# First cross attention with 32-row score tiles and steps by pairs of query tiles; router with its first rows copied ahead of the second norm

## The edit

Cross attention 0: `Kd` keeps two heads' columns (128) in place of eight heads' (512), masked by the parity of the head. A score product reads 32 partitions (two heads) of q and of `Kd` and writes 128 columns, group g into bank g, so that four products with different row groups follow each other; one step covers two query tiles and all four banks 0-3. The plan is by pairs: scores, exp of both, sums of both, with the side steps placed between; `exp` and `sums` become steps of their own. The mix reads its transposed tiles in the new order of heads. The next stage's norm is taken in steps over the last two batch rows. Router: in the front the first rows' copy comes before the second norm, and the first logits before the second rows.

```diff
--- before.py
+++ after.py
@@ -1050,9 +1050,9 @@
...
 
-            NC, J = D // P, P // HD
+            NC = D // P
             tile = tiles_of(lanes[0])
-            w = {"wq": tile(DC, D), "wk": tile(DC, D), "wv": tile(DC, D), "wo": tile(NC, D), "kmask": tile(J * SC),
+            w = {"wq": tile(DC, D), "wk": tile(DC, D), "wv": tile(DC, D), "wo": tile(NC, D), "kmask": tile(2 * SC),
                  "bq": tile(NC), "bk": tile(NC), "bv": tile(D), "bo": tile(D), "ctx": tile(D)}
@@ -1065,7 +1065,7 @@
...
             NC = D // P
-            J = P // HD
+            G = P // 32
             HC = H // 2
@@ -1075,7 +1075,7 @@
...
                 ctxT = sb(st, tag + "ctxT", [P, DC, P])
-                Kd = [sb(st, f"{tag}Kd{i}", [P, NC, J * SC]) for i in range(2)]
+                Kd = [sb(st, f"{tag}Kd{i}", [P, NC, 2 * SC]) for i in range(2)]
                 Vd = [sb(st, f"{tag}Vd{i}", [P, HC, 2 * HD]) for i in range(2)]
@@ -1113,34 +1113,42 @@
...
                     side("values", 0)
-                    for n in range(4 * B + 10):
-                        b, t = n // 4, n % 4
-                        if b < B:
-                            step("scores", b, t, unit_no=n % 2)
-                        if t == 0 and b + 2 < B:
-                            step("stats", b + 2)
-                        if b == B - 2:
-                            step(("next_stats", "next_apply")[t % 2], t // 2)
-                        if 0 <= n - 3 < 4 * B:
-                            side("turn", (n - 3) // 4, (n - 3) % 4)
-                        if b + 1 < B:
-                            if t == 0:
+                    for b in range(B + 1):
+                        for t in (0, 2):
+                            n = 4 * b + t
+                            if n >= 3:
+                                side("turn", (n - 3) // 4, (n - 3) % 4)
+                            if b < B:
+                                step("scores", b, t)
+                            if t == 0 and b + 1 < B:
                                 side("rows", b + 1)
-                            elif t == 1:
+                            if t == 2 and b:
+                                side("mix", b - 1)
+                            if 2 <= n < 4 * B + 2:
+                                side("turn", (n - 2) // 4, (n - 2) % 4)
+                            if b < B:
+                                step("exp", b, t)
+                            if t == 0 and b + 1 < B:
                                 side("context", b + 1)
+                            if b < B:
+                                step("exp", b, t + 1)
+                            if t == 0 and b + 1 < B:
                                 side("queries", b + 1)
-                            elif t == 2:
+                            if b < B:
+                                step("sums", b, t)
+                            if t == 0 and b + 2 < B:
+                                step("stats", b + 2)
+                            if t == 0 and b + 1 < B:
                                 side("keys", b + 1)
-                                if b + 2 < B:
-                                    step("ctx_load", b + 2)
-                        if t == 2 and 0 <= b - 1 < B:
-                            side("mix", b - 1)
-                        if t == 2 and b + 2 < B:
-                            step("apply", b + 2)
-                        if b + 1 < B and t == 3:
-                            side("values", b + 1)
-                        if t == 0 and 0 <= b - 2 < B:
-                            side("out", b - 2)
+                            if t == 2 and b + 1 < B:
+                                side("values", b + 1)
+                            if t == 2 and b:
+                                side("out", b - 1)
+                            if t == 2 and b + 2 < B:
+                                step("ctx_load", b + 2)
+                                step("apply", b + 2)
+                            if b in (B - 2, B - 1):
+                                step(("next_stats", "next_apply")[t // 2], b - B + 2)
 
@@ -1210,7 +1218,7 @@
...
                                                         op=ALU.add).then_inc(C["bias_done"], 1)
-                            elif kind == "scores":
+                            elif kind == "exp":
                                 b, t = arg
@@ -1275,11 +1283,14 @@
...
                                     pe.wait_ge(C["k_done"], b + 1)
-                                take(u, C["shift_done"], n)
-                                for c in range(NC):
-                                    last = nc.tensor.matmul(unit(u)[:, c * J * SC:(c + 1) * J * SC],
-                                                            qT[b % 2][:, c, t * P:(t + 1) * P], Kd[b % 2][:, c, :],
-                                                            start=True, stop=True)
+                                take("scores", C["shift_done"], 2 * n)
+                                for i in range(2):
+                                    for c in range(NC):
+                                        for g in range(G):
+                                            rows, at = slice(32 * g, 32 * g + 32), (2 * i + c) * 2 * SC
+                                            last = nc.tensor.matmul(ps[:, g, at:at + 2 * SC],
+                                                                    qT[b % 2][rows, c, (t + i) * P:(t + i + 1) * P],
+                                                                    Kd[b % 2][rows, c, :], start=True, stop=True)
                                 last.then_inc(C["s_ready"], 1)
@@ -1296,8 +1307,8 @@
...
                                     last = nc.tensor.matmul(
-                                        ps[32 * (c % 4):32 * (c % 4) + 32, 2 * u + c // 4, :], Vd[b % 2][:, c, :], PT[:, c, :],
-                                        start=True, stop=True)
+                                        ps[32 * (c % 4):32 * (c % 4) + 32, 2 * u + c // 4, :], Vd[b % 2][:, c, :],
+                                        PT[:, 2 * (c % 4) + c // 4, :], start=True, stop=True)
                                 last.then_inc(C["mix_ready"], 1)
@@ -1307,7 +1318,7 @@
...
                                 last.then_inc(C["out_ready"], 1)
-                        pe.wait_ge(*reader[0])
+                        pe.wait_ge(*reader["scores"])
                         keep_warm(0, 10)
@@ -1321,12 +1332,9 @@
...
 
-                        waiting = []
                         for kind, arg, n, u in steps:
-                            if kind == "scores":
-                                waiting.append(n)
-                                if n <= 3:
-                                    exp_of(waiting.pop())
+                            if kind == "exp":
+                                exp_of(n)
                             elif kind == "apply":
@@ -1357,8 +1365,6 @@
...
                                                      ACT.Copy).then_inc(C["pT_done"], 1)
-                                if waiting:
-                                    exp_of(waiting.pop())
                             elif kind == "mix":
@@ -1418,9 +1424,9 @@
...
                                     last = nc.vector.scalar_tensor_tensor(
-                                        out=Kd[b % 2][:, c, :].rearrange("p (j n) -> p j n", j=J),
-                                        in0=unit(u)[:, c * SC:(c + 1) * SC].rearrange("p (o n) -> p o n", o=1).broadcast_to([P, J, SC]),
-                                        scalar=bk[:, c:c + 1], in1=kmask[:].rearrange("p (j n) -> p j n", j=J),
+                                        out=Kd[b % 2][:, c, :].rearrange("p (j n) -> p j n", j=2),
+                                        in0=unit(u)[:, c * SC:(c + 1) * SC].rearrange("p (o n) -> p o n", o=1).broadcast_to([P, 2, SC]),
+                                        scalar=bk[:, c:c + 1], in1=kmask[:].rearrange("p (j n) -> p j n", j=2),
                                         op0=ALU.add, op1=ALU.mult)
@@ -1437,15 +1443,17 @@
...
                                 dve.wait_ge(C["s_ready"], n)
-                                sc = unit(u).rearrange("p (h n) -> p h n", n=SC)
-                                link(nc.vector.reduce_max(top[:, t, :], sc, AX.X))
-                                nc.vector.tensor_tensor(
-                                    Pq[:, t, :, :], sc, top[:, t, :].rearrange("p (h o) -> p h o", o=1).broadcast_to([P, H, SC]),
-                                    ALU.subtract).then_inc(C["shift_done"], 1)
-                                if n > 1:
-                                    sums(n - 1)
-                                if n == 4 * B:
-                                    sums(n)
+                                for i in range(2):
+                                    sc = ps[:, 0:G, i * 4 * SC:(i + 1) * 4 * SC].rearrange("p g (k n) -> p g k n", n=SC)
```

(13 more changed lines are left out.)

## The program it belongs to

```python
# cross attention 0: B=8, L=512, S=64, D=256, H=16 heads, E=16 a head
q = (Q @ Wq + bq).reshape(B, L, H, E)
k = (K @ Wk + bk).reshape(B, S, H, E)
v = (V @ Wv + bv).reshape(B, S, H, E)
scores = jnp.einsum('blhe,bshe->bhls', q, k)
A = jax.nn.softmax(scale * scores, axis=-1)
out = jnp.einsum('bhls,bshd->blhd', A, v).reshape(B, L, H * E)
return out @ We + be
# router and expert part of layer 0
xn2 = _ln(x, ln2_g, ln2_b)
xt = xn2.reshape(b * s, d)
probs = jax.nn.softmax(xt @ gate_w, axis=-1)
rm = jax.nn.gelu(xt @ rW1 + rb1, approximate=False) @ rW2 + rb2
coef = jax.nn.softmax(xt @ coef_w + coef_b, axis=-1)
```

## Baseline

| what | us |
|---|---|
| median of 3 runs | 3004.82 |
| profiled execution, span | 3006.3 |
| TensorE / VectorE / ScalarE / GpSimd busy over the span | 2775.5 / 1564.8 / 1098.0 / 618.6 |
| cross attention 0: first score product to end of last `out` product | 498.99 to 702.62 |
| VectorE's reduce_max of a score tile (L1441), mean of 32 | 1.218 |
| its subtraction (L1442), mean of 32 | 1.224 |
| its reduce_sum (L1382), mean of 32 | 1.206 |
| VectorE's wait for GpSimd's rstd of the next stage, at 668.26 | 3.33 |
| the same at 652.97, for the norm of its other copy | 3.45 |
| router: first transposes start, loop's first hidden product | 1250.21, 1276.63 |

### Profiler output for the unedited kernel

How to read it: one execution, slowest core, us unless ns; L and a number is a source line. 1 busy time by engine, 2 the same in 40 slices (tenths; PEclk the granted TensorE clock), 3 DMA queues, 4 the chain that set the end, 5 groups by cost and what they waited for, 6 DMA issues and landing times. The chain is left out here.

```text
span 3006.3 us, 39221 instructions
## 1 busy us (share of the span) xinstructions
PE 2775.5 (92%) x15306; PEld 1624.4 (54%) x15306; DVE 1564.8 (52%) x2590; ACT 1098.0 (37%) x1439; POOL 618.6 (21%) x786
## 2 busy tenths in 40 slices
PE   6999998987899998699989999899999899999999
PEld 3444544553233322366668888445555567776555
DVE  4667775876788888433111111277776454452322
ACT  2444444542555655312112222144444434331110
POOL 1333434441123221100400000212110122220000
PEclk8899999999999999799999999989999999999999
DMA  6424421200011111210135555425343100000000
GB/s 88 51 36 55 68 30 38 59 18 29 29 52 52 60 37 37 66 56 14 56 110 184 185 184 189 61 37 68 40 68 42 45 3 23 12 0 8 14 14 21
DMA packets 150861, 168.27 MB, mean 56 GB/s; under 512 B 25692, under 2 KB 137692, under 8 KB 150684
## 3 DMA queue, kind: packets, MB, share of 16 engines
q1 hardware_dynamic: 145800, 151.79, 22.7%
q0 software_dynamic: 4912, 14.42, 1.5%
HBM read 85.93 MB, written 24.90 MB: 37 GB/s over the span
## 5 line engine op out<-in xcount | busy, mean ns | idle before, releaser
L1005 DVE TENSOR_REDUCE a1Mx<-ps 128x2 f32<-128x1024 f32 x256 | 306.4, 1211 | 47.4 <-PE ps L794 42.9
L881 ACT ACTIVATE a1Pt<-ps 128x1024 f32<-128x1024 f32 x256 | 256.6, 1022 | 161.3 <-PE ps L772 161.1
L1005 DVE TENSOR_REDUCE a0Mx<-ps 128x4 f32<-128x512 f32 (+2 forms) x192 | 197.5, 1039 | 90.9 <-PE ps L754 89.6
L1005 DVE TENSOR_REDUCE a2Mx<-ps 128x4 f32<-128x512 f32 (+2 forms) x192 | 197.3, 1040 | 71.8 <-PE ps L754 71.6
L840 PE MATMUL ps<-xnT,lane 128*128 128x512 f32 x384 | 194.5, 633 | 15.5 <-DVE a0parts L1026 4.9
L881 ACT ACTIVATE a0Pt<-ps 128x1024 f32<-128x1024 f32 (+1 forms) x192 | 164.0, 879 | 114.1 <-PE ps L777 112.7
L881 ACT ACTIVATE a2Pt<-ps 128x1024 f32<-128x1024 f32 (+1 forms) x192 | 164.1, 880 | 105.3 <-PE ps L754 105.3
L2399 ACT ACTIVATE e_hT<-ps,e_b 128x256 f32<-128x256 f32 x184 | 77.1, 470 | 290.1 <-PE ps L2362 290.1
L754 PE MATMUL ps<-mask_q,identb 128*128 128x128 bf16 (+2 forms) x704 | 177.2, 252 | 0.0
L2371 PE MATMUL ps<-e_w,e_hT 128*128 128x256 f32 x736 | 165.0, 382 | 11.7 <-ACT e_hT L2399 11.7
L2362 PE MATMUL ps<-e_xsT,e_w 128*128 128x256 f32 x736 | 164.4, 382 | 2.6 <-DMA e_w<-L_ffn_W 2.6
(11 more groups left out here) (326 smaller groups left out, 5035.0 us busy)
## 6 DMA issues: line engine op xcount, KB each, us to landing
e_w<-L_ffn_W SPq DMA_DIRECT2D x46, 1024.0 KB, 7.5
a0Q<-a0parts SPq DMA_DIRECT2D x64, 128.0 KB, 4.2
a0K<-a0parts SPq DMA_DIRECT2D x64, 128.0 KB, 5.8
a1Q<-a1parts SPq DMA_DIRECT2D x128, 64.0 KB, 2.6
a1K<-a1parts SPq DMA_DIRECT2D x128, 64.0 KB, 2.6
a2Q<-a2parts SPq DMA_DIRECT2D x64, 128.0 KB, 4.2
a2K<-a2parts SPq DMA_DIRECT2D x64, 128.0 KB, 5.7
sorted_rows<-x0zeros SPq DMA_DIRECT2D x8, 768.0 KB, 4.0
```

The lines of the kernel that those rows point to most:

```text
L881: nc.scalar.activation(to[:, hs[0]:hs[-1] + 1, 0:w], unit_view(bank, len(hs), w), ACT.Exp, scale=1.0 / math.sqrt(HD)).then_inc(A["exp_done ...
L1005: nc.vector.reduce_max(cols, unit_view(bank, len(hs), w), AX.X).then_inc(A["max_done"], 1)
```

## Expected

TensorE was taken to set the pace in cross attention 0, VectorE after the change. 3004.8 less 20 (six full rows), 4 (last two rows) and 6.5 (router) gave about 2975 us; prediction 2976, range 2964 to 2996.

## Measured

The edit saved 1.1% of the run time.

The changed kernel took 2963.56 us (median of 4 runs, 2958.23 to 2973.38) against 3002.97 (2998.3 to 3008.43) for the kernel before; the ratio is 0.9891, 95% interval 0.9864 to 0.9917, which is 33 us less (25 to 41), worked out as (1 - ratio) x 3002.97. The forecast was 2976, range 2964 to 2996, so 29 us less; carried over by the ratio, the 3004.82 us of the kernel before become 2972 us.

What follows compares the result with a forecast made beforehand.

Steps and rivals of the forecast that it cites:

- Row strips overlap as column strips do: Cross attention 0 scores: four 32-row strips overlap, so a tile's scores fall from 1.9 to about 1 us.
- VectorE then binds, 20.6 us a batch row: Cross attention 0: TensorE needs about 20 us a row, so VectorE sets the pace at 20.6, waits of about 1.3 included.
- 20 us in six full rows, 4 in the last two: Cross attention 0: 3.7 us less per full row, about 20 after a slower start; about 4 more from vanished norm waits.
- Router, 6.5 us: Router front: copies and first logits move into and beside VectorE's 9.71 us wait for the second rows, saving about 6.5 us.
- The strongest way to the other side: Cross attention 0 scores: row strips don't overlap, 4.2 us a pair, plus single-buffer waits; about 3020 us; chance of slower 0.05.

## Looking back

### Why the direction and the size were right, and where the steps were not

**Main cause.** TensorE's score products in cross attention 0 are four times as many and short, and those of different 32-row strips overlap, loads and products: 32 passes in 1.17 us for two query tiles, where the full array took 1.88 us for one. Ordering the same 32 passes strip by strip, nothing else, made them 2.82 us and took the gain away (2991.9 us, ratio to before 0.9995, against 0.9891 for the whole change), though the router's new front, 8 us by itself, stayed in. As a strip's products also write one PSUM bank, the runs do not tell whether it is the change of strip or of bank that lets neighbours overlap. The Trainium skill, "TensorEngine Tiling (Array Packing)", Key Properties, says that tiles run weight loads and matmuls in parallel, and "TensorE: Matmul & The Clock Gate", Part 3, that a load overlaps matmuls in flight only when the row group differs. The traces agree that different strips overlap: the covered time of 512 loads is 17.0 us with the strips in turn and 45.5 us strip by strip. They do not bear out the "only": 512 loads of 199 ns are 102 us end to end, so in one strip they overlap as well, and they lie within the 48.7 us that the products cover.

**"Row strips overlap as column strips do": right, undersized.** A tile's scores were put at about 1 us, since 16 weight loads would hold them; no run shows such a floor. They took 0.59 us, as the loads overlap across strips as well.

**"VectorE then binds, 20.6 us a batch row": wrong.** It takes 21.06 us, and both engines are busy for 90% of it. VectorE's own work is 18.9 us of that, near the 19.2 forecast; its waits are 2.2 us, not 1.3. The bound is a chain through both: VectorE frees a shared unit, TensorE transposes and makes scores, VectorE reduces them. Adding 1.65 us of TensorE time to each of a row's two pairs lengthened the row by 3.21 us, nearly one for one; had VectorE bound, TensorE's idle 10% would have swallowed part of it.

**"20 us in six full rows, 4 in the last two": wrong split, right sum by luck.** The forecast for the six rows was 7.8 us too high, that for the last two 8.7 too low. Of the eight batch rows, 0 to 5 gave 12.2 us (137.2 to 125.0), rows 6, 7 and the end 12.7 (66.4 to 53.7). The six rows gave less since a steady row gains 3.3 us, not 3.7, and the first two gain nothing (39.9 to 40.8); the granted clock was 0.92 there against 1.00 before, and the new order was the slower one there in the other kernels too (46.5 with full-array products in the new order, 35.8 with strips in the old one). The last two gave three times the forecast. The reason given there, VectorE's two waits of 3.4 us for GpSimd's rstd, was tested alone, with the norm spread out and nothing else changed: the waits vanished, the two steps that had waited took 2.88 us each instead of 1.38, the stretch shrank by only 2.3 us, and the kernel took the same time (ratio 0.9999). The new order with full-array products took 58.8 us there, and strips in the old order 65.5, so most of this part comes from the order by pairs; which step of it was not separated.

**The strips gain alone, the order only with them.** Strips in the old order: 14 us less (2983.4 us, interval 8 to 21). The new order with full-array products: nothing gained (3000.7 us, ratio 1.0015), even with the router's new front in it; a row took 25.49 us and VectorE waited 3.43 us for a pair's scores, which have one buffer there instead of two. Strips and order together, with the router as before, 20 us less (2975.1 us, interval 13 to 28). By the times the 6 us that the order adds are within the noise; the traces have them, the stage taking 230.0 us with strips in the old order and 218.4 with both, 3.4 us of which the granted clock took ahead of the first scores.

**Router, 6.5 us: right.** The front shrank by 7.2 us, and the reordering alone made the kernel 8 us faster (interval 1 to 14): copies and logits moved into a wait for a load. VectorE meets a new wait of 3.47 us for a row load in the loop, where TensorE's products hide most of it (the loop took 244.6 us instead of 243.2).

**What was not the change.** The two profiled executions differ by 50 us, more than any cause of it: 12 us lie in attention 0, whose code is the same. The kernel before with only the next stage's norm spread out, whose code there is untouched too, had it 11.6 us shorter as well, and was no faster over 10 runs. What differs is the granted clock: in the windows from 200 to 225, 425 to 450 and 475 to 500 us it was 0.80, 0.80 and 0.73 in the kernel before and 1.00, 0.99 and 1.00 in that one, and laid side by side product by product the two traces come apart by 5, 4 and 3 us there. The same low clock at the start of the cross attention (first q products in 6.03 us, against 3.65) accounts for another 3 us of the stage. What remains, 25 us in the stage and 7 in the router, meets the 33 us of the ratio.

**The strongest way to the other side** was that strips do not overlap, at 0.13 us a pass, 4.2 us a pair, with the scores in one buffer. The strip-by-strip order is the nearest that was run: its passes still took only 0.088 us each, its row 24.27 us, as before the change. What 0.13 us a pass would have cost no run shows.

### What to carry to other kernels

Where the contraction is 16 deep, as here, try products on 32-row strips in place of a block-diagonal full-array product, and let neighbouring instructions go round the strips; the same products strip by strip gained nothing here. Before naming the engine that binds after a change, follow one period of the chain: two engines at 90% may wait for each other, and then time added to one of them counts nearly in full (3.21 of 3.30 us a row here). Set two profiled executions side by side stage by stage, and take what an untouched stage moved off the account before explaining the total.

### What the runs showed of the hardware that was not expected

- Weight loads of different 32-row strips overlap: 32 passes of 32 rows and 128 streamed columns in 1.17 us, 0.037 us a pass, though each load is shown as 199 ns. In one strip the overlap is smaller, 0.088 us a pass.
- VectorE's subtract and multiply of four 128x256 blocks took 1.38 us alone and 2.60 (changed kernel) or 2.88 us (norm spread out) where GpSimd multiplied a 128x1024 block at the same time, and 1.98 us where the two ran together for 0.9 us: VectorE's wait for GpSimd had kept the two apart, and taking it away was paid back in duration. That the one causes the other was seen in these cases only, not tested by itself. The changed kernel's timeline:

```profile
647.37 3.76 POOL L1224 TENSOR_TENSOR x0Pq<-x0Pq,x0rs 128x1024 f32<-128x1024 f32 x2 [4.13 <-DVE x0rs L1389]
...
649.65 2.60 DVE L1418 TENSOR_SCALAR xn<-kept,mv,rstd 128x256 f32<-128x256 f32 x4
```

- The granted clock in a stretch of untouched code moved a profiled execution by 12 us. Thirty executions of the kernel before on one chip ranged from 2983 us (mean granted clock 0.975) to 3012 us (0.966).
